# A fused eight-stage kernel: batch-norm statistics moved behind the maxima, a stage barrier taken out, and the last router's transposes issued two products later

## The chip, the cores and the metric

The kernel runs on the 8 cores of one Trainium2 chip. Each core has TensorE (PE in the rows), VectorE (DVE), ScalarE (ACT), GpSimd (POOL) and SyncE (SP), which run on their own and meet at semaphores. The metric is the device time of the slowest core in microseconds. A profile is of one execution; its rows are of core 0, the slowest one.

## The reference

`x` is (4, 128, 32, 32). The network is a local attention over 5x5 windows, a non-local block with a batch norm, a causal attention over 1024 tokens, a mixture of 8 experts, a Mamba-like scan and a second mixture of 8 experts. Cut to the part that the change touches:

```python
theta = conv1x1(x, theta_w, theta_b); phi = maxpool(conv1x1(x, phi_w, phi_b)); g = maxpool(conv1x1(x, g_w, g_b))
attn = softmax(theta^T phi, axis=-1)                  # 1024 queries, 256 keys, 4 images
wy = conv1x1(attn @ g, W_w, W_b)
wy = (wy - mean(wy)) * rsqrt(var(wy) + 1e-5) * gamma + beta   # over all 4 images
x = wy + x
t = tokens(x); t = t + attention(layernorm(t)) ...
# second mixture: router logits -> top 2 -> weights w[token, expert]; out = sum_e w[:, e] * (gelu(t W1[e] + b1) W2[e] + b2)
```

Because the batch norm's mean and variance are over all four images, every core computes the non-local block for all of them and only then goes on with its own image; the last mixture is computed for the core's own half of the tokens.

## The kernel before

Each engine has its own instruction stream, written out by hand as one function per stage; a semaphore count is waited for where data crosses engines. Between some stages stands `end_stage(eng, k)`: each of PE, DVE, ACT and POOL drains, adds one to `stage_end`, and waits until all four have.

**Stage 2**, the non-local block, goes over `NT = 8` tiles of 512 queries. For tile u the work is, in the order in which it depends on each other, with the letters used from here on:

- S(u), TensorE `scores(u)`: 8 products into two PSUM banks (`ps<-pg,th` and `ps<-phi_low,th`, L736).
- M(u), VectorE `maxima(u)`: the row maxima (`negmax<-ps`, L1393).
- E(u), ScalarE `exps(u)`: 4 exponentials with row sums (`prob<-ps,negmax`, L1926).
- R(u), VectorE `invert(u)`: reciprocal of the sums (`rsum<-sum`, L1398).
- N(u), GpSimd: 4 scalings (`prob<-prob,rsum`, L2280).
- T(u), TensorE `transposes(u)`: 8 transposes into two banks (L746).
- C(u), VectorE, and A(u), ScalarE, `copy_probT(u)`: the two halves copied out (`prob1T<-ps`, L1403 and L1932).
- P(u), TensorE `weighted(u)`: 2 products, recorded as 4 instructions (`ps<-prob1T,gT`, L754). It needs C(u) and A(u).
- W(u), ScalarE `copy_wy(u)`: the result out of PSUM (`WY<-ps,wb`, L1937).
- B(u), VectorE `stats(u)`: its batch-norm statistics (`bst<-WY`, L1407).

TensorE's stream is, for each u, S(u+1), P(u-1), T(u). VectorE's is, for each n, M(n+1), R(n+1), C(n), B(n-2). ScalarE's is E(n+1), W(n-1), A(n). Behind the loop TensorE issues 20 products that nothing reads (`idle(20, 0)`, L722), VectorE aggregates the statistics, ScalarE takes the root (`bstd`, L1953), VectorE makes scale and shift, ScalarE applies them to WY in two halves (L1957), and VectorE adds them to X in 8 pieces of 128 columns (`XO<-X,WY`, L1438). After the barrier the layer norm's first products over XO follow, one for each half of 512 columns (`ps<-XO,centre`, L792), and behind it stage 3, the causal attention.

**The last stage**, `experts2`, has 32 steps j (8 experts e, 4 blocks f each). up(j) is three products (`xl/xh` with `moe_w1`), down(j) three more (`moe_hl/moe_hh` with `moe_w2`); ScalarE makes two GELU passes for each j between them (`moe_h`, `moe_hh`, L2110 and L2112) and VectorE one subtraction. The router's weights are ready on VectorE as rows for each token; TensorE turns them (`turn_weights`, L917), ScalarE copies them out (`moe_wT<-ps`, L2073), and `spread(e)` (L990) multiplies them by a selector, which must be done before expert e's output is weighed. TensorE issues six ups, the turn, then waits for ScalarE's copy and goes on with spread(0) and down(0), down(1), up(6), down(2), up(7), spread(1), down(3). ScalarE's copy stands behind its fourth pair of GELU passes:

```python
for j in range(m.steps):
    up(j)
    if j == 3:
        copy_weights(m, 0)
```

Of the kernel before, what the change touches and what calls it, by code (L numbers as in the profile page):

```python
# [25 lines left out]
NT = T // TT  # L26
# [66 lines left out]
def build(nc, A, out):  # L93
    ctx = ExitStack()
    with ctx:
        def sem(name):
            return ctx.enter_context(nc.semaphore(name))
# [209 lines left out]
        def in_parts(pe, dst, wh, wl, xh, xl, start=True, stop=True):  # L307
# [89 lines left out]
            "mean_mm", "sq_done", "var_mm", "std_done", "xn_done", "xh_done"))  # L397
        centre_ready = sem("centre_ready")
        rstd_ready, rb_mm, rms_std, rms_ready, rms_mm = (sem(n) for n in (
# [36 lines left out]
        def end_stage(eng, k, meanwhile=None):  # L436


            eng.drain().then_inc(stage_end, 1)
            if meanwhile:  # L440
                meanwhile()
            eng.wait_ge(stage_end, ENGINES * (k + 1))
# [83 lines left out]
        def _(sp):  # L526
# [22 lines left out]

            sp.wait_ge(stage_end, ENGINES * 3)  # L550
            load(MAMBA, W_STAGE5)
# [13 lines left out]
        def _(pe):  # L565
# [159 lines left out]
            def stage2(k):  # L725
# [52 lines left out]
                idle(20, 0)  # L778
                end_stage(pe, k)

            def norm(c, k, src, cols, rms=False, moe=None):
# [7 lines left out]
                if moe:  # L789
                    wait_loaded(pe, MOE1 if moe is moe1 else MOE2)  # L790
                for i, x in enumerate(cols):
                    pe.matmul(ps[:, i, :], centre[:], src[:, x], start=True, stop=True).then_inc(mean_mm, 1)  # L792
                for i in range(len(cols)):
# [180 lines left out]
            def experts2(m, k):  # L974
# [28 lines left out]
                for j in range(EARLY2):  # L1003
                    up(j)
                pe.wait_ge(wp_ready, 2)
                turn_weights(m, 0)
                pe.wait_ge(wT_out, moe1.tiles + 1)
                for j in range(m.steps):
                    if j >= EARLY2:
                        up(j)  # L1010
                    if j % fc == fc - 1:
                        spread(j // fc)
                    if j >= DOWN_LAG:
                        down(j - DOWN_LAG)
# [246 lines left out]

            stage1()
            stage2(0)
            norm(0, 1, XO, BOTH)
            stage3(2)
            norm(1, None, XO, BOTH, moe=moe1)
            experts1(moe1, 3)
            norm(2, None, XO, BOTH, rms=True)
            stage5(None)
            experts2(moe2, 4)  # L1270

        @block.vector
        def _(dve):
# [113 lines left out]
            def stage2(k):  # L1387
# [28 lines left out]
                for n in range(NT + 2):  # L1416
                    if n + 1 < NT:
                        maxima(n + 1)
                        invert(n + 1)
                    if n < NT:  # L1420
                        copy_probT(n)
                    if n >= 2:
                        ins = stats(n - 2)

# [8 lines left out]
                for i in range(NB):  # L1433
                    dve.wait_ge(bn_out, i * P // TT + 1)
                    x = slice(i * P, (i + 1) * P)
                    hf, part, at = i // 4, i // 2 % 2, slice(i % 2 * P, (i % 2 + 1) * P)
                    blocks = "p (j x y) -> p j x y"
                    dve.tensor_tensor(XO[:, x].rearrange("p (y j x) -> p j x y", y=BS, x=BS),  # L1438
                                            X[:, x].rearrange(blocks, y=BS, x=BS),
                                            WY[:, 0, part, hf, at].rearrange(blocks, y=BS, x=BS), ALU.add)  # L1440
                end_stage(dve, k)

# [360 lines left out]

            stage1()
            stage2(0)
            norm(0, 1, XO, BOTH, XN)
            stage3(2)
            norm(1, None, XO, BOTH, XN, moe=moe1)
            experts1(moe1, 3)
            norm(2, None, XO, BOTH, xr, rms=True)  # L1810
            stage5(None)
            experts2(moe2, 4)

        @block.scalar
        def _(act):
# [103 lines left out]
            def stage2(k):  # L1919
# [25 lines left out]
                for n in range(NT + 1):  # L1945
                    if n + 1 < NT:
                        exps(n + 1)
                    if n >= 1:
                        copy_wy(n - 1)
                    if n < NT:  # L1950
                        copy_probT(n)
                act.wait_ge(bn_ready, 1)
                act.activation(bstd[:], bmv[:, 1:2], ACT.Sqrt, bias=eps5[:]).then_inc(bstd_ready, 1)  # L1953
                act.wait_ge(bn_ready, 2)
                for hf in range(2):
                    wy = WY[:, 0, :, hf, :]
                    act.activation(wy, wy, ACT.Identity, bias=bshift[:], scale=bscale[:]).then_inc(bn_out, 1)  # L1957
                end_stage(act, k)

# [141 lines left out]
            def experts2(m, k):  # L2101
# [17 lines left out]
                for j in range(m.steps):  # L2119
                    up(j)  # L2120
                    if j == 3:
                        copy_weights(m, 0)
                    if j % fc == fc - 1 and j // fc >= 1:
                        copy_spread(j // fc - 1)
# [94 lines left out]

            stage1()  # L2220
            stage2(0)
            norm(0, 1, XO, BOTH)
            stage3(2)
            norm(1, None, XO, BOTH, moe=moe1)
            experts1(moe1, 3)
            norm(2, None, XO, BOTH, rms=True)
            stage5(None)
            experts2(moe2, 4)

        @block.gpsimd  # L2230
        def _(pool):
# [40 lines left out]
            def stage2(k):  # L2272
# [3 lines left out]
                for u in range(NT):  # L2276
# [4 lines left out]
                    ins.then_inc(p1_norm, 1)  # L2281
                end_stage(pool, k)

# [92 lines left out]
            stage1()  # L2376
            stage2(0)
            norm(1)
            stage3(2)
            experts1(moe1, 3)  # L2380
            stage5(None)
            experts2(moe2, 4)

# [85 lines left out]
```

## Time and profile before

| | |
|---|---|
| median of 3 runs | 585.5 us (584.25 to 585.64) |
| the profiled execution's own time | 584.59 us |
| its span, slowest core (core 0) | 582.8 us; the other cores 578.5 to 581.2 us |
| TensorE busy | 534.4 us, 92% of the span |
| stage 2's loop, core 0 | about 190 to 226.5 us of the span |
| the last mixture, core 0 | about 529 us to the end |

The span runs from the first to the last instruction of a core; 1.8 us of the profiled execution's time lie outside it. Times inside the profile are counted from the span's start.

### The profile page before, as it was taken

What the parts mean: (1) busy time and instruction counts of PE and PEld (TensorE: products, weight loads), DVE (VectorE), ACT (ScalarE), POOL (GpSimd) and SP (SyncE); (2) the same over time, 40 slices, a digit from 0 to 9 for tenths busy, and PEclk for the clock granted to TensorE, in tenths of its full rate; (3) what the DMA queues carried; (4) which work ended last, traced back from release to release, by engine and by line L of the source; (5) the groups of instructions that cost most, each with busy time, mean ns of one, the idle gap of its engine ahead of it and who ended that gap; (6) DMA issues with size and microseconds to landing.
All of it is one profiled execution on the core that took longest, in us unless ns stands there. A gap on an engine that the chain in (4) does not pass through costs nothing.

```text
span 582.8 us, 11540 instructions; the slowest of 8 cores (578.5 to 582.8 us)
## 1 busy us (share of the span) xinstructions
PE 534.4 (92%) x4316; PEld 421.3 (72%) x4346; DVE 397.8 (68%) x765; ACT 379.7 (65%) x825; POOL 195.7 (34%) x249
## 2 busy tenths in 40 slices
PE   3788999999998987999999999999999799898997
PEld 2677888888864553677788888888666488466885
DVE  3568798898964454576778666766366877647665
ACT  4357788778775565666767666556465566447996
POOL 3334565465632431022323322232552003600223
PEclk9979999999999899999999999999989899997999
DMA  8600000000000000000000000020291000000000
GB/s 202 216 1 3 1 3 3 2 2 2 3 6 9 5 1 1 0 2 1 1 2 2 1 0 1 1 76 0 79 267 42 0 2 1 1 1 1 1 1 18
DMA packets 7546, 14.02 MB, mean 24 GB/s; under 512 B 3948, under 2 KB 5700, under 8 KB 7108
## 3 DMA queue, kind: packets, MB, share of 16 engines
q1 hardware_dynamic: 7492, 13.29, 7.8%
q8 instruction: 35, 0.57, 0.4%
q14 instruction: 19, 0.16, 0.1%
HBM read 12.76 MB, written 0.26 MB: 22 GB/s over the span
## 4 chain that ended last, share of the span: by engine, by line
PE 64%; issue 10%; POOL 9%; ACT 8%; DVE 6%; DMA 1%; SPq 1%; PEld 1%; PEldq 1%; DVEq 0%; ACTq 0%; POOLq 0%
PE ps L309 11%; PE ps L310 10%; PE ps L311 10%; PE ps L873 6%; PE ps L676 3%; POOL qm L2244 3%; POOL prob L2252 3%; PE ps L642 3%; PE ps L663 2%; PE ps L754 2%; PE ps L653 2%; DMA wmaskf<-in_wmask 1%; ACT prob L1926 1%; PE ps L578 1%; PE ps L792 1%
## 5 line engine op out<-in xcount | busy, mean ns | idle before, releaser
L2306 POOL TENSOR_SCALAR prob<-prob,rsum 128x128 f32<-128x128 f32 (+3 forms) x64 | 47.9, 748 | 135.9 <-DVE rsum L1513 135.9
L305 DVE TENSOR_TENSOR pTl<-ps,pTh 128x512 fp32r<-128x512 f32 (+2 forms) x96 | 50.3, 552 | 48.1 <-ACT pTh L2049 48.0
L1876 ACT ACTIVATE od<-ps 32x256 f32<-32x256 f32 x128 | 47.9, 374 | 33.1 <-PE ps L676 32.0
L2049 ACT ACTIVATE pTh<-ps 128x512 fp32r<-128x512 f32 (+2 forms) x96 | 43.6, 489 | 26.2 <-PE ps L873 25.0
L2252 POOL TENSOR_TENSOR prob<-prob,sum 128x512 f32<-128x512 f32 x32 | 34.4, 1075 | 71.0 <-DVE sum L1349 71.0
L2040 ACT ACTIVATE prob<-ps,nmax 128x128 f32<-128x128 f32 (+3 forms) x64 | 47.5, 742 | 8.4 <-DVE nmax L1506 8.0
L1506 DVE TENSOR_REDUCE nmax<-ps 128x1 f32<-128x128 f32 (+3 forms) x64 | 47.9, 748 | 0.2 <-PE ps L863 0.2
L305 DVE TENSOR_TENSOR moe_hl<-moe_h,moe_hh 128x512 fp32r<-128x512 f32 x48 | 35.7, 746 | 16.5 <-ACT moe_hh L2112 14.6
L873 PE MATMUL ps<-ident,prob 128*128 128x128 f32 x288 | 43.1, 277 | 0.9 <-POOL prob L2306 0.8
L642 PE MATMUL ps<-k,qm 64*64 64x64 f32 x1024 | 38.3, 227 | 4.6 <-POOL qm L2244 0.4
L642 PEld LDWEIGHTS ps<-k,qm 64*64 64x64 f32 x1024 | 33.8, 140 | 11.5 <-issue 11.5
L873 PEld LDWEIGHTS ps<-ident,prob 128*128 128x128 f32 x288 | 33.2, 141 | 10.2 <-POOL prob L2306 6.5
L309 PE MATMUL ps<-pTl,vh 128*128 128x512 f32 (+1 forms) x96 | 37.5, 391 | 1.1 <-DVE pTl L305 1.1
L2244 POOL TENSOR_TENSOR qm<-q,hmask 128x512 f32<-128x512 f32 x32 | 33.9, 1061 | 13.4 <-ACT q L1851 9.0
L676 PE MATMUL ps<-probT,vw 64*128 64x128 f32 x512 | 38.1, 289 | 0.1
L309 PE MATMUL ps<-xl,qh 128*128 128x512 f32 (+2 forms) x96 | 37.5, 391 | 0.0
L676 PEld LDWEIGHTS ps<-probT,vw 64*128 64x128 f32 x512 | 32.1, 191 | 4.8 <-issue 2.3
L663 PE MATMUL ps<-w,xband 128*128 128x128 f32 x256 | 35.2, 282 | 0.0
L1340 DVE TENSOR_REDUCE max<-ps 128x8 f32<-128x512 f32 x32 | 21.9, 685 | 18.1 <-PE ps L642 17.6
L310 PE MATMUL ps<-xh,ql 128*128 128x512 f32 (+2 forms) x96 | 33.3, 347 | 0.0
L311 PE MATMUL ps<-pTh,vh 128*128 128x512 f32 (+1 forms) x96 | 33.3, 347 | 0.0
L311 PE MATMUL ps<-xh,qh 128*128 128x512 f32 (+2 forms) x96 | 33.3, 347 | 0.0
(351 smaller groups left out, 1443.6 us busy)
## 6 DMA issues: line engine op xcount, KB each, us to landing
moe_w<-in_moe_w SPq DMA_DIRECT2D x2, 2048.0 KB, 12.9
X<-in_x SPq DMA_DIRECT2D x4, 512.0 KB, 9.1
wqkvT<-in_wqkv SPq DMA_DIRECT2D x1, 1536.0 KB, 10.8
moe_w<-in_moe_w SPq DMA_DIRECT2D x2, 512.0 KB
wmaskf<-in_wmask SPq DMA_DIRECT2D x1, 768.0 KB, 7.1
cwb<-in_cwb SPq DMA_DIRECT2D x1, 640.0 KB, 5.1
self<-in_sel SPq DMA_DIRECT2D x1, 512.0 KB, 6.4
wproj<-in_wproj SPq DMA_DIRECT2D x1, 512.0 KB, 10.5
```

The lines of the kernel that those rows point to most:

```text
L305: return eng.tensor_tensor(dst, whole, high.bitcast(F32), ALU.subtract)
L309: pe.matmul(dst, wh, xl, start=start, stop=False)
L310: pe.matmul(dst, wl, xh, start=False, stop=False)
L311: return pe.matmul(dst, wh, xh, start=False, stop=stop)
L642: mm = pe.matmul(ps[half, n % 2, s * KB:(s + 1) * KB].rearrange("p (x y) -> p x y", y=WIN), qm[half, n % 2, j, :, :].rearrange("p h q -> p ...
L676: mm = pe.matmul(ps[:, 4 + u, m * P:(m + 1) * P], vw[keys, n % 2, m, :], probT[keys, n % 2, m, :], start=True, stop=True)
L873: mm = pe.transpose(ps[:, 4 + bank, m * P:(m + 1) * P], prob_keys(s, first + m, 1), ident[:])
L1506: dve.tensor_reduce(nmax2[:, s % 8:s % 8 + 1], banks.rearrange("p b k -> p (b k)")[:, 0:(t + 1) * P], AX.X, ALU.max, negate=True).then_inc ...
L1876: ins = act.activation(od[r, n % 2, :, :, :].rearrange("p h s q -> p s h q"), own, ACT.Copy)
L2244: pool.tensor_tensor(qm[:, n % 2, :, :, :], q.unsqueeze(2).broadcast_to([P, NB, H0 // 2, QB]), hmask[:].unsqueeze(1).unsqueeze(3).broadcas ...
L2252: pool.tensor_tensor(pr, pr, sum0[:, n % 2, :].unsqueeze(2).broadcast_to([P, NB, KB]), ALU.mult)\
L2306: pool.tensor_scalar(pr, pr, rsum2[:, s % 4:s % 4 + 1], 1.0, ALU.mult, ALU.mult).then_inc(nm_done, 1)
```

## The change

Five edits go together.

1. VectorE in stage 2: B(n-2) stands directly behind M(n+1), ahead of R(n+1) and C(n).
2. ScalarE in stage 2: A(n) stands ahead of W(n-1). Behind the loop a root of a constant is taken (`early_sqrt`) ahead of the wait for the aggregated statistics.
3. The barrier behind stage 2 is gone on all four engines. In its place VectorE counts `bn_added` after each 4 of its 8 adds, and the layer norm's first product of each half waits for its own count. Later barriers are renumbered; SyncE's wait for the stage behind the attention is renumbered with them and names the same point.
4. TensorE in the last stage: down(0), down(1) and up(6) come ahead of the turn, and down(2) and up(7) come between the turn and the wait; spread(0) then stands directly ahead of spread(1).
5. ScalarE in the last stage: the copy of the turned weights stands behind the seventh pair of GELU passes (j = 6), no longer behind the fourth.

```diff
@@ TensorE, stage2 and norm
                 idle(20, 0)
-                end_stage(pe, k)
...
                 for i, x in enumerate(cols):
+                    if c == 0:
+                        pe.wait_ge(bn_added, i + 1)
                     pe.matmul(ps[:, i, :], centre[:], src[:, x], start=True, stop=True).then_inc(mean_mm, 1)
@@ TensorE, experts2
                 for j in range(EARLY2):
                     up(j)
-                pe.wait_ge(wp_ready, 2)
-                turn_weights(m, 0)
-                pe.wait_ge(wT_out, moe1.tiles + 1)
                 for j in range(m.steps):
                     if j >= EARLY2:
                         up(j)
-                    if j % fc == fc - 1:
+                    if j == EARLY2:
+                        pe.wait_ge(wp_ready, 2)
+                        turn_weights(m, 0)
+                    if j == EARLY2 + 1:
+                        pe.wait_ge(wT_out, moe1.tiles + 1)
+                        spread(0)
+                    if j >= EARLY2 and j % fc == fc - 1:
                         spread(j // fc)
@@ VectorE, stage2
                 for n in range(NT + 2):
                     if n + 1 < NT:
                         maxima(n + 1)
+                    if n >= 2:
+                        ins = stats(n - 2)
+                    if n + 1 < NT:
                         invert(n + 1)
                     if n < NT:
                         copy_probT(n)
-                    if n >= 2:
-                        ins = stats(n - 2)
...
+                    if i % 4 == 3:
+                        ins.then_inc(bn_added, 1)
-                end_stage(dve, k)
@@ ScalarE, stage2
                     if n + 1 < NT:
                         exps(n + 1)
+                    if n < NT:
+                        copy_probT(n)
                     if n >= 1:
                         copy_wy(n - 1)
-                    if n < NT:
-                        copy_probT(n)
+                early_sqrt()
                 act.wait_ge(bn_ready, 1)
...
-                end_stage(act, k)
@@ ScalarE, experts2
-                    if j == 3:
+                    if j == EARLY2:
                         copy_weights(m, 0)
@@ GpSimd, stage2
-                end_stage(pool, k)
```

How VectorE's stream stands inside stage 2's loop, one turn and the start of the next, before:

```order
L1393 TENSOR_REDUCE negmax<-ps 128x4 [waits f_exp,f_mm]
L1398 RECIPROCAL rsum<-sum 128x4 [waits p1_norm,f_exp]
L1403 COPY prob1T<-ps 128x512 [waits wy_mm,t1_mm]
L1407 BN_STATS bst<-WY 128x6 [waits wy_out]
L1393 TENSOR_REDUCE negmax<-ps 128x4 [waits f_exp,f_mm]
```

and the same turn in the changed kernel:

```order
L1397 TENSOR_REDUCE negmax<-ps 128x4 [waits f_exp,f_mm]
L1411 BN_STATS bst<-WY 128x6 [waits wy_out]
L1402 RECIPROCAL rsum<-sum 128x4 [waits p1_norm,f_exp]
L1407 COPY prob1T<-ps 128x512 [waits wy_mm,t1_mm]
L1397 TENSOR_REDUCE negmax<-ps 128x4 [waits f_exp,f_mm]
```

The statistics moved from between the copy and the next maxima to between the maxima and the reciprocal, which waits for ScalarE's exponentials.

On TensorE, in the last stage, from the last product of up(5) on, before (`moe_rows` are the router's weights, `moe_w2h` marks a down, `moe_w1h` an up):

```order
L311 MATMUL ps<-xh,moe_w1h 128x512
L917 MATMUL ps<-identb,moe_rows 128x128 [waits wp_ready]
L917 MATMUL ps<-identb,moe_rows 128x128 x3
L990 MATMUL ps<-moe_wT,sel 128x512 [waits wT_out]
L309 MATMUL ps<-moe_hl,moe_w2h 128x512 [waits h_out,wl_out]
```

and in the changed kernel, from the last product of up(6) on:

```order
L311 MATMUL ps<-xh,moe_w1h 128x512
L918 MATMUL ps<-identb,moe_rows 128x128 [waits wp_ready]
L918 MATMUL ps<-identb,moe_rows 128x128 x3
L309 MATMUL ps<-moe_hl,moe_w2h 128x512 [waits h_out]
L310 MATMUL ps<-moe_hh,moe_w2l 128x512
L311 MATMUL ps<-moe_hh,moe_w2h 128x512
L309 MATMUL ps<-xl,moe_w1h 128x512 [waits g_out]
L310 MATMUL ps<-xh,moe_w1l 128x512
L311 MATMUL ps<-xh,moe_w1h 128x512
L991 MATMUL ps<-moe_wT,sel 128x512 [waits wT_out]
L991 MATMUL ps<-moe_wT,sel 128x512
L309 MATMUL ps<-moe_hl,moe_w2h 128x512 [waits h_out]
```

The wait for ScalarE's copy (`wT_out`) stood directly behind the turn; now down(2) and up(7) stand between them, and both spreads are behind the wait.

ScalarE's stream around that copy, in the changed kernel: three pairs of GELU passes that followed the copy now stand ahead of it, the last of them here.

```order
L2116 ACTIVATE moe_h<-ps,moe_b 128x512 [waits h_out,up_mm]
L2118 ACTIVATE moe_hh<-ps,moe_b 128x512 [waits dn_mm]
L2079 ACTIVATE moe_wT<-ps 128x512 [waits wT_mm]
L2116 ACTIVATE moe_h<-ps,moe_b 128x512 [waits h_out,up_mm]
L2118 ACTIVATE moe_hh<-ps,moe_b 128x512 [waits dn_mm]
L2123 ACTIVATE moe_cb<-ps 128x512 [waits cb_mm]
```

## Rows read from the trace of the kernel before

**Rows 1.** The page: head, and part 4, the chain that ended last.

```profile
span 582.8 us, 11540 instructions; the slowest of 8 cores (578.5 to 582.8 us)
...
PE 64%; issue 10%; POOL 9%; ACT 8%; DVE 6%; DMA 1%; SPq 1%; PEld 1%; PEldq 1%; DVEq 0%; ACTq 0%; POOLq 0%
```

**Rows 2.** Windows of core 0: busy us and granted clock.

```profile
core 0: us, PE busy (x) PEld busy (x) DVE busy (x) ACT busy (x) POOL busy (x), PEclk, DMA share, GB/s
...
203.00:221.00 18.00, 14.62 (x72) 8.53 (x72) 10.01 (x17) 12.01 (x41) 7.39 (x17) 1.00 0.00 0
...
534.70:536.50 1.80, 0.44 (x5) 0.23 (x4) 1.80 (x4) 1.80 (x5) 0.00 (x0) 1.00 0.00 0
```

**Rows 3.** Timeline, stage 2, one turn: start, length, engine, line, [idle before <-releaser].

```profile
206.49 0.18 DVE L1398 RECIPROCAL rsum<-sum 128x4 f32<-128x4 f32 x1 [2.00 <-ACT prob L1926]
206.59 0.68 DVE L1403 COPY prob1T<-ps 128x512 f32<-128x512 f32 x1
...
206.91 0.61 ACT L1932 ACTIVATE prob1T<-ps 128x512 f32<-128x512 f32 x1
207.18 0.68 DVE L1407 BATCH_NORM_STATS2 bst<-WY 128x6 f32<-128x512 f32 x1
...
207.58 1.98 PE L754 MATMUL ps<-prob1T,gT 128*128 128x512 f32 x4 [0.57 <-ACT prob1T L1932]
207.78 1.21 DVE L1393 TENSOR_REDUCE negmax<-ps 128x4 f32<-128x1024 f32 x1
```

**Rows 4.** Timeline, stage 2, the turns that hold no statistics yet.

```profile
194.04 0.66 DVE L1403 COPY prob1T<-ps 128x512 f32<-128x512 f32 x1
...
194.61 1.21 DVE L1393 TENSOR_REDUCE negmax<-ps 128x4 f32<-128x1024 f32 x1
...
194.84 1.95 PE L754 MATMUL ps<-prob1T,gT 128*128 128x512 f32 x4 [0.45 <-DVE prob1T L1403]
...
197.92 0.66 DVE L1403 COPY prob1T<-ps 128x512 f32<-128x512 f32 x1
...
198.78 1.23 DVE L1393 TENSOR_REDUCE negmax<-ps 128x4 f32<-128x1024 f32 x1 [0.20 <-PE ps L736]
```

**Rows 5.** Timeline, stage 2, from M(7) to the layer norm's first product.

```profile
216.76 1.21 DVE L1393 TENSOR_REDUCE negmax<-ps 128x4 f32<-128x1024 f32 x1
...
221.05 1.98 PE L754 MATMUL ps<-prob1T,gT 128*128 128x512 f32 x4 [1.63 <-ACT prob1T L1932]
...
227.44 1.28 ACT L1953 ACT_TABLE_LOAD   x1
...
228.73 0.29 ACT L1953 ACTIVATE bstd<-bmv,eps 128x1 f32<-128x1 f32 x1
...
230.69 1.94 DVE L1438 TENSOR_TENSOR XO<-X,WY 128x128 f32<-128x128 f32 x8 [0.88 <-ACT WY L1957]
232.71 1.98 PE L792 MATMUL ps<-XO,centre 128*128 128x512 f32 x4 [1.70 <-DVEq L439]
```

**Rows 6.** Timeline of ScalarE: two small activations, one behind the other.

```profile
497.86 0.28 ACT L2197 ACTIVATE sums<-ps 128x128 f32<-128x128 f32 x1
498.03 1.02 ACT L2165 ACTIVATE le<-ps 128x1024 f32<-128x1024 f32 x1
```

**Rows 7.** Timeline, last mixture: the turn, the copy, the two spreads.

```profile
534.75 0.40 PE L917 MATMUL ps<-identb,moe_rows 128*128 128x128 bf16 x4
...
535.26 0.73 ACT L2112 ACTIVATE moe_hh<-ps,moe_b 128x512 fp32r<-128x512 f32 x1
...
535.83 0.65 ACT L2073 ACTIVATE moe_wT<-ps 128x512 fp32r<-128x512 bf16 x1
...
536.52 0.50 PE L990 MATMUL ps<-moe_wT,sel 128*128 128x512 f32 x1 [1.38 <-ACT moe_wT L2073]
...
540.33 0.40 PE L990 MATMUL ps<-moe_wT,sel 128*128 128x512 f32 x1
...
540.56 0.39 PE L309 MATMUL ps<-moe_hl,moe_w2h 128*128 128x512 f32 x1
```

More of the change, by code:

```diff
@@ L397, in build @@
             "mean_mm", "sq_done", "var_mm", "std_done", "xn_done", "xh_done"))
-        centre_ready = sem("centre_ready")
+        centre_ready, bn_added = sem("centre_ready"), sem("bn_added")
         rstd_ready, rb_mm, rms_std, rms_ready, rms_mm = (sem(n) for n in (
@@ L548, in _ @@
             load(MOE1, moe1.loads())
-            sp.wait_ge(stage_end, ENGINES * 3)
+            sp.wait_ge(stage_end, ENGINES * 2)
             load(MAMBA, W_STAGE5)
@@ L1262, in _ @@
             stage1()
-            stage2(0)
-            norm(0, 1, XO, BOTH)
-            stage3(2)
+            stage2(None)
+            norm(0, 0, XO, BOTH)
+            stage3(1)
             norm(1, None, XO, BOTH, moe=moe1)
-            experts1(moe1, 3)
+            experts1(moe1, 2)
             norm(2, None, XO, BOTH, rms=True)
             stage5(None)
-            experts2(moe2, 4)
+            experts2(moe2, 3)
         @block.vector
@@ L1437, in stage2 @@
                     blocks = "p (j x y) -> p j x y"
-                    dve.tensor_tensor(XO[:, x].rearrange("p (y j x) -> p j x y", y=BS, x=BS),
+                    ins = dve.tensor_tensor(XO[:, x].rearrange("p (y j x) -> p j x y", y=BS, x=BS),
                                             X[:, x].rearrange(blocks, y=BS, x=BS),
                                             WY[:, 0, part, hf, at].rearrange(blocks, y=BS, x=BS), ALU.add)
-                end_stage(dve, k)
+                    if i % 4 == 3:
+                        ins.then_inc(bn_added, 1)
             def norm(c, k, src, cols, dst, rms=False, moe=None):
@@ L1804, in _ @@
             stage1()
-            stage2(0)
-            norm(0, 1, XO, BOTH, XN)
-            stage3(2)
+            stage2(None)
+            norm(0, 0, XO, BOTH, XN)
+            stage3(1)
             norm(1, None, XO, BOTH, XN, moe=moe1)
-            experts1(moe1, 3)
+            experts1(moe1, 2)
             norm(2, None, XO, BOTH, xr, rms=True)
             stage5(None)
-            experts2(moe2, 4)
+            experts2(moe2, 3)
         @block.scalar
@@ L2220, in _ @@
             stage1()
-            stage2(0)
-            norm(0, 1, XO, BOTH)
-            stage3(2)
+            stage2(None)
+            norm(0, 0, XO, BOTH)
+            stage3(1)
             norm(1, None, XO, BOTH, moe=moe1)
-            experts1(moe1, 3)
+            experts1(moe1, 2)
             norm(2, None, XO, BOTH, rms=True)
             stage5(None)
-            experts2(moe2, 4)
+            experts2(moe2, 3)
         @block.gpsimd
@@ L2376, in _ @@
             stage1()
[L2377 to L2380, printed above, removed]
+            stage2(None)
+            norm(0)
+            stage3(1)
+            experts1(moe1, 2)
             stage5(None)
-            experts2(moe2, 4)
+            experts2(moe2, 3)
 def kernel(**inputs):
```

## The prediction, made before the changed kernel ran

> **What bounds the kernel now.** The page's head and its part 4, the chain that ended last, come first [rows 1]: 64% of the chain is TensorE, 9% GpSimd, 8% ScalarE, 6% VectorE, 10% issue. Work hands over between engines all along the span, so a microsecond counts only where the engine that it is taken from ends a wait of the next. The reader should then look at the two places that are edited, in the timeline.
>
> In stage 2 the windows show TensorE busy for 14.62 of 18.00 us at a granted clock of 1.00, the upper level of 2.4 GHz [rows 2]: it waits about a fifth of the time, and not for its clock. What it waits for is a ring between VectorE and ScalarE. VectorE makes the maxima, waits 2.00 us for ScalarE's four exponentials, then takes the reciprocal, the copy and the statistics, and only then the next maxima [rows 3]. Nothing in that ring runs beside anything else in it. Its period in the last four turns is (216.76 - 198.78) / 4 = 4.50 us [rows 4, 5]; between M(2) and M(3), where no statistics stand yet, it is 198.78 - 194.61 = 4.17 us [rows 4].
>
> Behind the loop everything is one chain: last W, statistics, aggregate, root, scale, apply, 8 adds in 1.94 us, and the layer norm's first product 0.08 us behind the last add (230.69 + 1.94 = 232.63, product at 232.71) [rows 5].
>
> In the last stage TensorE turns the router's weights at 534.75 and then waits 1.38 us for ScalarE's copy, which starts at 535.83 behind the GELU passes queued ahead of it [rows 7].
>
> **Statistics behind the maxima.** B(n-2) takes 207.18 + 0.68 - 207.27 = 0.59 us of the ring, since the copy ended at 206.59 + 0.68 = 207.27 and the pipelined start hides the rest [rows 3]. In its new place VectorE would sit idle for 2.00 us anyway, so it is hidden as long as it ends within that. It needs W(n-2), which ScalarE finishes before it starts the exponentials that the reciprocal waits for, so the statistics cannot be late to the ring: that cover can't go. Without the 0.59 the ring alone would turn in 4.50 - 0.59 = 3.91 us.
>
> But then TensorE comes next. P(n-1) waits for C(n-1); behind it stand T(n) and S(n+2), for which M(n+2) waits. From the start of P(0) to that of M(3) are 198.78 - 194.84 = 3.94 us, and that M is the one whose row names TensorE as what ended its wait [rows 4]. From the start of an M to the end of its C are 197.92 + 0.66 - 194.61 = 3.97 us, and from the end of C to P 194.84 - (194.04 + 0.66) = 0.14 us [rows 4]. This loop takes two turns: (3.94 + 3.97 + 0.14) / 2 = 4.03 us each, slower than 3.91, so it sets the new period. The bounds are 3.91 (VectorE's ring alone) and 4.17 (the turn seen without statistics). Four periods change: 4 x (4.50 - 4.03) = 1.88 us; between the bounds 1.3 to 2.4.
>
> GpSimd's scaling stays inside this. Four instructions take 4 x 7.39 / 17 = 1.74 us [rows 2]. R(n) starts 1.21 + 2.00 = 3.2 us behind M(n) [rows 3], so N(n) ends near 5.3 with the hand-over. T(n) stands behind P(n-1), which starts 3.97 + 0.14 = 4.11 us behind M(n) and holds TensorE for some 1.8, so T(n) starts near 5.9. That is 0.6 us of slack.
>
> **The two copies of ScalarE.** A(n) ended at 206.91 + 0.61 = 207.52, later than C(n) at 207.27, and P started at 207.58 behind it [rows 3]. With A ahead of W it starts about 0.6 us earlier and ends before C. Inside the loop that is already in the 4.03, where P is taken behind C. At the loop's end it counts once: from M(7) to P(6) were 221.05 - 216.76 = 4.29 us [rows 5], and will be 3.97 + 0.14 = 4.11. Gain 0.18 us. W(n-1) comes 0.5 us later, and nothing but B waits for it soon: in the loop B has its 2 us, and at the end W(6) runs beside T(7)'s copies and P(7), ahead of W(7).
>
> **The early root.** The table load of the root stands at 227.44, directly behind the last W, and ends at 228.72, and the root follows at 228.73 [rows 5]: the automatic load was already ahead of the wait. So `early_sqrt` brings the load no earlier and puts one tiny activation ahead of the root. Two small activations start 498.03 - 497.86 = 0.17 us apart [rows 6]. Bounds: 0, if the aggregate came later than the load (it doesn't), and the row's own 0.28. I take a loss of 0.15.
>
> **The barrier.** TensorE got past it 0.08 us behind the last add, so the barrier itself costs next to nothing; what costs is that the first half's product waits for the second half's adds. With `bn_added` it can start behind 4 of 8 adds: 1.94 / 2 = 0.97 us earlier. The second half's product follows about 0.96 us later in TensorE's order (4 recorded instructions in 1.98 us [rows 5]), just when the last add ends. So the whole layer norm, a chain of square, variance, root and spread, moves up by 0.97. Lower bound 0.5, if the counted adds run slower or the second product is late; upper 1.05 with the 0.08 gone too.
>
> The Trainium skill (VectorE: DVE Perf Modes, section The DRAIN you can't avoid) says that a semaphore on a Vector instruction adds nothing, since the pipe empties behind every instruction anyway. By it the two counts are free, as I take them; the 8 adds here have none between them, so no row shows it.
>
> **The turn two products later.** At first sight 1.38 us of TensorE's wait are filled with down(0), down(1), up(6), down(2) and up(7). But ScalarE's copy moves too, from behind its fourth pair of GELU passes to behind its seventh: six passes of 535.83 - 535.26 = 0.57 us, so it starts at 535.83 + 3.42 = 539.25 and ends 0.65 later at 539.90 [rows 7]. TensorE, from 534.75 on: the five triples take 0.69 us each, of which 540.56 - 536.52 = 4.04 us before hold five, and two spreads of together 0.57 (the second is 540.56 - 540.33 = 0.23) [rows 7]. With 0.3 for the turn it comes to the wait at 534.75 + 3.47 + 0.3 = 538.5, and waits until 539.94: about 1.4 us again. Then two spreads, and down(3) starts at 539.94 + 0.57 = 540.51, against 540.56. Gain 0.05 us: the wait is moved, not removed. ScalarE runs ahead by about half a microsecond after that, but TensorE is the one waited for from here on. Bounds: -0.2 and +1.38.
>
> **The sum.** -1.88 - 0.18 + 0.15 - 0.97 - 0.05 = -2.93 us, all of it on one chain, and everything behind it, SyncE's loads of the later weights too, is released by events that move along. The profiled execution took 584.59 us, 1.8 around its span; less 2.93 that is 581.7. The median of the runs is 0.9 above it, which gives 582.6. I say 582.3, between them.
>
> **Rivals.**
>
> *A, only part of the gain (the loop's period stays near 4.17, or the norm gains half).* For it: with the slack of 0.6 us at GpSimd and of a few tenths at T's copies, several engines now sit close to the period, and small waits can add up. Against: M(3) shows the limit with TensorE named. Sum: -1.3 - 0.18 + 0.28 - 0.5 = -1.7 us, 583.8 against the median. This is the case of no measurable difference.
>
> *B, TensorE's wait in the last stage does go.* For it: 1.38 us in the row, and 3.5 us of other work put into it. Against: the order of ScalarE's stream, six GELU passes ahead of the copy. It would hold only if ScalarE ran well ahead there, and it is busy 1.80 of 1.80 us [rows 2]. Sum: -2.93 - 1.33 = -4.3 us, 581.2 from the median and 580.3 from the profiled execution.
>
> *C, slower: TensorE's clock falls.* In the last stage TensorE now meets its wait in the midst of its products, and in stage 2 its mix of products and transposes is closer packed. At half clock every microsecond of TensorE's work that was bound by it takes two. To use up 2.93 us it would have to run 5.9 us at 1.2 GHz where it now runs at 2.4, and for slower by 0.3% some 9.4 us. Against it: the granted clock was 1.00 over 203 to 221 with waits of 0.57 us in each turn, and 1.00 in the window that holds the 1.38 us wait [rows 2, 3]. Taken at 10 us of half clock it gives 585.5 - 2.93 + 5 = 587.6 us.
>
> The Trainium skill (TensorE: Matmul & The Clock Gate, Part 4: PE-mode transpose) says that transposes do not count as busy for the clock gate as other products do. By that rule stage 2, with 8 transposes among its 20 products for each tile, could fall to 1.2 GHz, which is case C; the window at 1.00, with the same 8 in it, speaks against it.
>
> **How the numbers follow.** 0.3% of 585.5 is 1.75 us, about what a measurement of this kernel can tell from no change. The forecast (-2.3 to -3.5) has 0.62, A 0.22, B 0.08, C 0.05, and 0.03 is left for what I don't see. The forecast and B are faster by more than 0.3%, save where the run-to-run spread (584.25 to 585.64, 1.4 us) hides it, and part of A is too: faster 0.72, same 0.22, slower 0.06. The range reaches from B, 580.3, to the upper end of A with the spread on top, 584.9.
>
> **What would show it.** Right: M to M in stage 2 at 4.0 us from the fourth tile on; statistics inside ScalarE's exponentials, with R's idle time near 1.4 instead of 2.00; P's wait ended by VectorE's copy; M's by TensorE's scores; a warm-up root between table load and `bstd`; the norm's first product at the fourth add and 1.0 us closer to the first; and in the last stage a wait of about 1.4 us for `moe_wT` ahead of two spreads standing together. Wrong: a period near 4.2 or 3.9, a gap between the two norm products, a wait for `moe_wT` much shorter than 1.4, or a granted clock under 1.00 in 196 to 250 or 532 to 545 us.

## The result, and the profile after

| | before | after |
|---|---|---|
| median of 5 runs each, taken in turn | 585.5 us | 580.42 us |
| ratio, 95% interval | | 0.9919 [0.9897, 0.9940] |
| span of the profiled execution, slowest core | 582.8 us | 578.7 us |
| median span of the two dies' cores | 579.6 and 580.7 us | 575.5 and 576.5 us |
| mean granted clock of TensorE, by die | 0.981, 0.981 | 0.988, 0.988 |

Faster by 0.8%, 5.1 us between these medians; the forecast was 582.3. One of the five runs after, 643.63 us, had four cores at a mean granted clock of 0.83 to 0.88, and such executions are outside every comparison here. A repeat in another call, both kernels on one chip, gave 580.22 against 583.87 us, 0.9921 [0.9896, 0.9945]: 3.65 us. In that call and another one the kernel before had medians of 583.87 and 583.9 us, so the 585.5 of the first comparison, from which the forecast started, was itself 1.6 us high.

The slowest core of one execution is a poor ruler for single terms. A better one is each stretch of the program, taken on all 8 cores of each profile:

| stretch (letters as before) | before | after | forecast |
|---|---|---|---|
| start of the span to M(3) | 195.70 to 198.78, mean 197.29 | 195.69 to 198.55, mean 196.93 | |
| M to M, mean from M(3) to M(7) | 4.50 | 4.02 | 4.03 |
| M(7) to P(6) | 4.29 | 4.10 | 4.11 |
| P(6) to the aggregate | 7.13 | 7.10 | |
| aggregate to first add | 2.51 | 2.60 | 2.66 |
| first add to the norm's first product | 2.03 | 1.21 | 1.06 |
| that product to stage 3's first product | 8.53 | 8.50 | |
| **M(3) to stage 3, in all** | **42.47** | **39.57** | **39.59** |
| stage 3 to the second layer norm | 175.01 | 175.02 | |
| second to third norm (first mixture) | 47.96 to 49.16, mean 48.54 | 47.95 to 50.12, mean 48.26 | |
| third norm to the last mixture's first GELU pass | 64.93 to 65.86, mean 65.53 | 64.71 to 65.36, mean 64.83 | |
| its first part, third norm to the router's own norm | 55.98 | 55.76 | |
| its second part, router's own norm to that pass | 8.96 to 9.88, mean 9.55 | 8.96 to 9.61, mean 9.08 | |
| that pass to down(3) | 9.31 | 9.31 | 9.26 |
| down(3) to the end | 42.22 | 42.24 | |

A norm is counted here from its first product. The rows with one number hold within 0.05 us on all 8 cores, the one from stage 3 to the second norm within 0.1. Those with a range don't: from the start to M(3), from the second to the third norm, and from the router's own norm to the GELU pass. No edited code lies in the last two. Nor do the edits explain the first: the first product of stage 2, ahead of all of them, already came at 162.0 to 165.1 us before and 161.4 to 164.3 after, and M(2) to M(3) took 4.17 us in both.

Stage 2 after, one turn and the next, from the timeline of core 5, the slowest (start, length, engine, line, idle time and its releaser):

```profile
197.70 1.22 DVE L1397 TENSOR_REDUCE negmax<-ps 128x4 f32<-128x1024 f32 x1 [0.20 <-PE ps L736]
...
200.77 0.60 ACT L1938 ACTIVATE prob1T<-ps 128x512 f32<-128x512 f32 x1
200.93 0.18 DVE L1402 RECIPROCAL rsum<-sum 128x4 f32<-128x4 f32 x1 [1.40 <-ACT prob L1932]
201.02 0.68 DVE L1407 COPY prob1T<-ps 128x512 f32<-128x512 f32 x1
...
201.25 0.71 ACT L1943 ACTIVATE WY<-ps,wb 128x512 f32<-128x512 f32 x1
201.61 1.22 DVE L1397 TENSOR_REDUCE negmax<-ps 128x4 f32<-128x1024 f32 x1
...
201.80 1.95 PE L754 MATMUL ps<-prob1T,gT 128*128 128x512 f32 x4 [0.25 <-issue]
202.74 0.68 DVE L1411 BATCH_NORM_STATS2 bst<-WY 128x6 f32<-128x512 f32 x1
...
213.77 1.23 DVE L1397 TENSOR_REDUCE negmax<-ps 128x4 f32<-128x1024 f32 x1
...
217.87 1.96 PE L754 MATMUL ps<-prob1T,gT 128*128 128x512 f32 x4 [1.31 <-ACT prob1T L1938]
```

Set against [rows 3]: the statistics (202.74) stand between maxima and reciprocal, and R's idle time is 1.40 instead of 2.00. A (ends at 201.37) now comes before C (ends at 201.70), and P starts 0.10 behind C. The period is (213.77 - 197.70) / 4 = 4.02, and M(7) to P(6) is 217.87 - 213.77 = 4.10. It alternates, 3.91 from 197.70 to 201.61, where VectorE's ring is the limit, then 4.13, where TensorE is: two turns of 8.04 us, the two-turn loop of the prediction.

The end of stage 2 after, on the same core, to be set against [rows 5]:

```profile
224.22 1.28 ACT L1923 ACT_TABLE_LOAD   x1
224.97 0.37 DVE L1431 BATCH_NORM_AGGREGATE bmv<-bst 128x2 f32<-128x48 f32 x1
...
225.52 0.20 ACT L1923 ACTIVATE warm<-eps 128x1 f32<-128x1 f32 x1
225.63 0.28 ACT L1960 ACTIVATE bstd<-bmv,eps 128x1 f32<-128x1 f32 x1
...
227.56 1.96 DVE L1443 TENSOR_TENSOR XO<-X,WY 128x128 f32<-128x128 f32 x8 [0.88 <-ACT WY L1964]
228.77 1.95 PE L793 MATMUL ps<-XO,centre 128*128 128x512 f32 x4 [0.97 <-DVE XO L1443]
```

The aggregate was ready at 225.34, before the table load ended at 225.50, so the warm-up root only adds a place in the queue. The eight adds overlap, and so the fourth does not end at half of their 1.96 us. A window cut around its end shows the fourth and the fifth, and the view of the line shows how long one is (shortest, median, longest in ns):

```profile
228.24 0.60 DVE L1443 TENSOR_TENSOR XO<-X,WY 128x128 f32<-128x128 f32 x2
L1443 DVE TENSOR_TENSOR XO<-X,WY x8: 380/390/400, 227.6 to 229.1; 128x128 f32<-128x128 f32 x8
```

The fourth starts at 228.24 and ends at 228.62, and the norm's first product follows 0.15 later. On all 8 cores it is 0.15, and behind the barrier it was 0.09 from the end of the last add (0.08 by the rounded figures of [rows 5]).

The last mixture after, core 5, to be set against [rows 7]:

```profile
527.13 0.69 ACT L2116 ACTIVATE moe_h<-ps,moe_b 128x512 f32<-128x512 f32 x1
...
532.74 0.40 PE L918 MATMUL ps<-identb,moe_rows 128*128 128x128 bf16 x4
...
535.12 0.69 ACT L2079 ACTIVATE moe_wT<-ps 128x512 fp32r<-128x512 bf16 x1
...
535.87 0.73 PE L991 MATMUL ps<-moe_wT,sel 128*128 128x512 f32 x2 [1.28 <-ACT moe_wT L2079]
536.44 0.39 PE L309 MATMUL ps<-moe_hl,moe_w2h 128*128 128x512 f32 x1
```

The copy starts 7.99 us behind the first GELU pass (4.57 before, so the forecast's 3.42 later), the turn's result is 2 us old by then, and TensorE waits 1.28 us for it ahead of two spreads. down(3) starts at 9.31, as before.

The clock kept to its upper level where the new code runs, on all 8 cores from 196 to 250 and from 532 to 545 us. Here is core 5 (busy time of each engine, granted clock, DMA share, GB/s):

```profile
core 5: us, PE busy (x) PEld busy (x) DVE busy (x) ACT busy (x) POOL busy (x), PEclk, DMA share, GB/s
196.00:203.00 7.00, 6.75 (x37) 4.02 (x36) 4.66 (x8) 4.91 (x17) 3.64 (x8) 1.00 0.01 2
203.00:212.00 9.00, 8.75 (x46) 5.12 (x45) 5.52 (x9) 6.96 (x25) 3.71 (x9) 1.00 0.00 1
...
531.00:545.00 14.00, 12.72 (x59) 9.87 (x58) 9.22 (x14) 13.06 (x23) 1.80 (x1) 1.00 0.00 1
```

### The profile page after: what moved, and what is told of

It reads as the page before. It is cut to its first block, busy times and chain, and to the rows that moved or that the text cites. A ratio compares the mean times of both kernels' runs of the same rounds, so it can differ in the third digit from the quotient of the medians.

```text
span 578.7 us, 11565 instructions; the slowest of 8 cores (574.5 to 578.7 us)
## 1 busy us (share of the span) xinstructions
PE 533.0 (92%) x4346; PEld 415.5 (72%) x4346; DVE 398.3 (69%) x765; ACT 380.0 (66%) x826; POOL 195.2 (34%) x249
## 4 chain that ended last, share of the span: by engine, by line
PE 76%; DVE 8%; ACT 7%; issue 3%; POOL 1%; DMA 1%; SPq 1%; PEld 1%; PEldq 1%; ACTq 0%; DVEq 0%; POOLq 0%
PE ps L309 11%; PE ps L310 10%; PE ps L311 10%; PE ps L676 6%; PE ps L874 6%; PE ps L642 5%; PE ps L663 4%; PE ps L653 3%; PE ps L754 2%; PE ps L611 1%; DMA wmaskf<-in_wmask 1%; PE ps L639 1%; PE ps L736 1%; PE ps L618 1%; PE ps L578 1%
## 5 line engine op out<-in xcount | busy, mean ns | idle before, releaser
L642 PEld LDWEIGHTS ps<-k,qm 64*64 64x64 f32 x1024 | 32.4, 135 | 11.3 <-issue 11.3
L642 PE MATMUL ps<-k,qm 64*64 64x64 f32 x1024 | 36.8, 221 | 0.0
```

Of the source, the lines that this page charges most:

```text
L642: mm = pe.matmul(ps[half, n % 2, s * KB:(s + 1) * KB].rearrange("p (x y) -> p x y", y=WIN), qm[half, n % 2, j, :, :].rearrange("p h q -> p ...
```

## The experiments

Three kernels did one part each.

**Statistics alone** (`stats_only`): the kernel before with this edit.

```diff
                         maxima(n + 1)
+                    if n >= 2:
+                        ins = stats(n - 2)
+                    if n + 1 < NT:
                         invert(n + 1)
                     if n < NT:
                         copy_probT(n)
-                    if n >= 2:
-                        ins = stats(n - 2)
```

> The kernel before with the first edit alone: the statistics stand directly behind the maxima on VectorE; ScalarE's order, the barrier and the last stage are as before. Theory (the 0.59 us leaves the VectorE ring, then TensorE's loop sets the period, and here the weighted product still waits for ScalarE's copy behind copy_wy, 0.17 us later than for VectorE's): period in stage 2 near 4.1 us in place of 4.50, so 1.5 us off four periods, M(7) to P(6) still about 4.3, everything behind as before. Whole time -1.5 us. Rival (the time fell by 5 us because VectorE's order gave more than the sum said): period under 4.0 and -2.5 us or more.

Measured over 5 rounds: 583.47 against 583.9 us, 0.9988 [0.9965, 1.0010]. The whole time was expected to fall by 1.5 us, and its median does not show that; the mean of the 8 cores' spans over the executions compared fell by 1.3 us, from 580.0 to 578.7. The stretches are plainer: period 4.14, M(7) to P(6) 4.31, M(3) to stage 3 41.06 us on all 8 cores, 1.41 less. The rest of the way to 4.02 belongs to ScalarE, as core 0 shows (same columns):

```profile
203.26 0.70 ACT L1938 ACTIVATE WY<-ps,wb 128x512 f32<-128x512 f32 x1
203.50 0.68 DVE L1403 COPY prob1T<-ps 128x512 f32<-128x512 f32 x1
203.82 0.61 ACT L1933 ACTIVATE prob1T<-ps 128x512 f32<-128x512 f32 x1
...
204.49 1.98 PE L754 MATMUL ps<-prob1T,gT 128*128 128x512 f32 x4 [0.17 <-ACT prob1T L1933]
```

With W ahead of A, the copy A ends at 204.43, 0.25 behind C, and P waits for it in every turn. No run has the swap of A and W alone, but between this kernel and the changed one nothing else differs inside the loop. So the swap, on top of the statistics, is worth 4 x (4.14 - 4.02) = 0.48 in the loop and 4.31 - 4.10 = 0.21 at its end: 0.69 us. Its own paragraph in the forecast has 0.18; the larger part of it was booked under the statistics.

**Barrier alone** (`barrier_only`): the barrier behind stage 2 out and the two counts in; statistics, A and W, the early root and the last stage as before.

```diff
-                end_stage(pe, k)
...
+                    if c == 0:
+                        pe.wait_ge(bn_added, i + 1)
...
+                    if i % 4 == 3:
+                        ins.then_inc(bn_added, 1)
```

> The kernel before with the third edit alone: no barrier behind stage 2, the layer norm's two first products wait for 4 of the 8 adds each. Theory: first add to first product 1.2 us in place of 2.0, the loop's period stays 4.50, whole time -0.8 us. Rival (the barrier itself held something that other engines needed, so that its removal is the missing 2 us of the result): the stretch from the add to stage 3 or the attention behind it shorter by 1.5 us or more, whole time -2.5 us or more.

Measured: 582.95 against 583.9 us, 0.9984 [0.9958, 1.0010]; first add to product 1.20, period still 4.50, M(3) to stage 3 41.62 us, 0.84 less, and the attention behind it as long as before (175.02). The mean of the cores' spans fell by 1.2 us, to 578.8; the last experiment below explains 0.22 us of it. Core 0:

```profile
227.99 1.96 DVE L1439 TENSOR_TENSOR XO<-X,WY 128x128 f32<-128x128 f32 x8 [0.88 <-ACT WY L1959]
229.16 0.30 PEld L793 LDWEIGHTS ps<-XO,centre 128*128 128x128 f32 x2 [1.34 <-issue]
229.19 1.96 PE L793 MATMUL ps<-XO,centre 128*128 128x512 f32 x4 [0.88 <-DVE XO L1439]
230.00 0.32 PEld L793 LDWEIGHTS ps<-XO,centre 128*128 128x128 f32 x2 [0.54 <-DVE XO L1439]
```

The fourth add ends 1.06 us behind the start of the first, at 229.05, and the first product starts 0.15 later; the second half's weights are loaded at 230.00, 0.05 behind the last add. In the kernel before the fourth add ended 0.88 us ahead of the last. Those 0.88 less the longer hand-over (0.15 in place of 0.09) are the 0.82 of the table. The 8 adds take 1.96 us with the counts and 1.94 without, in the mean of the 8 cores, so two counts cost 0.02 us at most. The Trainium skill (VectorE: DVE Perf Modes, section The DRAIN you can't avoid) says that a semaphore behind each instruction costs nothing extra; the trace agrees to those 0.02 us.

**Last stage alone** (`last_only`): the kernel before, with the turn behind up(6) and the copy at `EARLY2`.

```diff
-                pe.wait_ge(wp_ready, 2)
-                turn_weights(m, 0)
-                pe.wait_ge(wT_out, moe1.tiles + 1)
...
+                    if j == EARLY2:
+                        pe.wait_ge(wp_ready, 2)
+                        turn_weights(m, 0)
+                    if j == EARLY2 + 1:
+                        pe.wait_ge(wT_out, moe1.tiles + 1)
+                        spread(0)
...
-                    if j == 3:
+                    if j == EARLY2:
                         copy_weights(m, 0)
```

> The kernel before with the fourth and fifth edits alone, those of the last stage. Theory: from the first GELU pass to down(3) 9.31 us as before, TensorE's wait for the turned weights about as long as before, only later; whole time within 0.3 us. Rival (the missing 2 us of the result come from here): that stretch, or the stretch behind down(3), shorter by 1 us or more, whole time -1 to -2 us.

Measured: 583.29 against 583.9 us, 0.9988 [0.9967, 1.0009]; first GELU pass to down(3) 9.31 or 9.32 us on seven cores, with a wait of 0.85 to 1.29 us, and down(3) to the end 42.21 to 42.39. The eighth, core 5, took 9.65 us with a wait of 0.15; its granted clock was 0.50 from 527 to 531 us, behind its first GELU pass at 528.15. The edit is worth nothing by itself, and the next run says why.

**The copy two steps sooner** (`copy_sooner`): the changed kernel, ScalarE's copy at `j == 4` instead of `j == EARLY2`.

> The changed kernel with ScalarE's copy of the turned weights behind its fifth pair of GELU passes (j = 4) in place of the seventh; TensorE's order as changed. Theory (what TensorE waits for is ScalarE's place in its queue): TensorE does not wait for the copy any more, first GELU pass to down(3) about 7.9 us in place of 9.3, whole time 1.2 to 1.4 us under the changed kernel, 6 us under the kernel before if the 2 us more than forecast are there again. Rival (ScalarE is the bound of this stretch, since it then has to wait for the turn ahead of its GELU passes): down(3) waits for the GELU of its own step in place of the weights, stretch 8.8 us or more, gain under 0.5 us.

Measured: 578.74 against 583.9 us, 0.9909 [0.9875, 0.9944]; first GELU pass to down(3) 7.99 to 8.01 on five cores (7.89 to 8.55 on all, mean 8.08), 1.2 to 1.3 less, and 42.19 to 42.40 behind it (mean 42.26, before 42.22). Core 2:

```profile
528.17 0.40 PE L918 MATMUL ps<-identb,moe_rows 128*128 128x128 bf16 x4
528.37 0.48 PE L309 MATMUL ps<-moe_hl,moe_w2h 128*128 128x512 f32 x1
528.60 0.60 ACT L2079 ACTIVATE moe_wT<-ps 128x512 fp32r<-128x512 bf16 x1 [0.41 <-PE ps L918]
...
529.85 0.62 PE L991 MATMUL ps<-moe_wT,sel 128*128 128x512 f32 x2
```

The copy now waits 0.41 us for the turn, and TensorE has work in between and waits for nothing. So with TensorE's new order the wait was ScalarE's queue alone, and the 1.3 us are real once it goes. No run moves the copy with TensorE's order left as it was, where the wait stands directly behind the turn; what the new order adds to the sooner copy is not shown.

**The change again** (`after_again`) gave the same stretches (period 4.02, M(3) to stage 3 39.58, first GELU pass to down(3) 9.31) and 3.65 us in the whole.

> The changed kernel once more, beside more runs of the kernel before on one chip. Theory (the code gives 2.9 us in stage 2 and 0.2 us behind it; the rest of the first result's 5.1 us was the spread of the runs and of the cores' clocks): the same stretches to 0.05 us, from M(3) to stage 3 39.57 us on each core, and the whole 3 to 4 us under the kernel before. Rival (there is a further steady gain of 2 us): 5 us under it again.

**Without the early root** (`no_root`): the line `early_sqrt()` out.

> The changed kernel without the early root of a constant. Theory: the aggregate to the first add takes 2.50 us in place of 2.60, nothing else moves, whole time within 0.3% of the changed kernel and 0.1 us less in the stretches. Rival (the early root does bring the table load forward): that stretch 1 us longer.

Measured: 580.49 against 583.87 us, 0.9934 [0.9910, 0.9958]; aggregate to first add 2.51, M(3) to stage 3 39.49. On core 0 the root follows the load (223.50) at once:

```profile
222.22 1.28 ACT L1959 ACT_TABLE_LOAD   x1
222.96 0.37 DVE L1431 BATCH_NORM_AGGREGATE bmv<-bst 128x2 f32<-128x48 f32 x1
223.51 0.29 ACT L1959 ACTIVATE bstd<-bmv,eps 128x1 f32<-128x1 f32 x1
```

The early root costs 0.09 us and brings nothing.

**Three more statistics a turn** (`more_stats`): the changed kernel with three extra `bn_stats` into a spare tile behind each B of the loop, to fill VectorE's wait.

> The changed kernel with three further statistics instructions of the same tile behind the one of each of the five turns n = 2 to 6, written to a spare tile that nothing reads. Theory (the statistics stand in ScalarE's shadow, of which 1.40 us are left over): three times 0.6 us is 0.4 us more than is left, so VectorE's ring takes the place of TensorE's loop: period near 4.3 us in place of 4.02, M(3) to M(7) 1.2 us longer, the reciprocal waits for nothing, whole time +1.5 us. Rival (each instruction on VectorE counts in the ring wherever it stands): period 4.02 + 1.8 = 5.8 us, whole time +7 us or more.

Measured: 582.43 against 583.87 us, 0.9972 [0.9947, 0.9997]; period 4.17, M(7) to P(6) 4.35, M(3) to stage 3 40.43, 0.86 more; the expectation had 1.2 for the four periods and 1.5 for the whole time. Core 0:

```profile
195.31 1.22 DVE L1398 TENSOR_REDUCE negmax<-ps 128x4 f32<-128x1024 f32 x1 [0.20 <-PE ps L737]
196.46 0.68 DVE L1412 BATCH_NORM_STATS2 bst<-WY 128x6 f32<-128x512 f32 x1
197.06 1.86 DVE L1428 BATCH_NORM_STATS2 spare_st<-WY 128x6 f32<-128x512 f32 x3
198.83 0.17 DVE L1403 RECIPROCAL rsum<-sum 128x4 f32<-128x4 f32 x1
198.91 0.67 DVE L1408 COPY prob1T<-ps 128x512 f32<-128x512 f32 x1
199.48 1.22 DVE L1398 TENSOR_REDUCE negmax<-ps 128x4 f32<-128x1024 f32 x1
```

R comes 3.52 us behind M instead of 3.23 and waits for nothing: VectorE is full, its own ring is 4.17, and that is the period. VectorE's wait holds the statistics and not quite 1.4 us more. My 4.3 was too much because it added the 0.3 to TensorE's 4.02; it goes on the ring's 3.9, which has slack to TensorE's loop first.

**Both repairs** (`both`): the copy at `j == 4` and no early root.

> The changed kernel with ScalarE's copy of the turned weights at j = 4 and without the early root, as the best version that the runs so far point to. Theory: 1.32 us less from the first GELU pass to down(3), 0.1 us less from aggregate to first add; whole time 1.4 us under the changed kernel and 4.5 to 5 us under the kernel before. Rival (the gain in the last stage is given back before the end): the stretch from down(3) to the end longer by 1 us.

Measured: 579.4 against 583.87 us, 0.9907 [0.9878, 0.9936]; M(3) to stage 3 39.49, first GELU pass to down(3) 7.86 to 8.29, mean 8.02. By the stretches it is the fastest version here, 1.4 us under the changed kernel; the whole times (579.4 and 580.2) can just not tell the two apart.

**A shift that no edit explains.** The least time from the third norm to the first GELU pass was 64.93 us in the kernels with stage 2's barrier and 64.70 in those without, `barrier_only` among them, though the code there is the same. The difference lies ahead of the router's own norm, 55.98 against 55.76 us on all 8 cores. What differed was when ScalarE's first square starts: 1.50 or 1.22 us behind the norm's product, the same on every core of a kernel. Four kernels put idle drain instructions into ScalarE's stream: two and eight into the kernel before and two into the changed one, ahead of the second norm, where ScalarE waits anyway; and one into the changed kernel at the place of the removed barrier.

```diff
+            for pad in range(2):
+                act.drain()
             norm(1, None, XO, BOTH, moe=moe1)
```

> The kernel before with two idle drain instructions more in ScalarE's stream, behind stage 3's barrier, where ScalarE waits anyway. In the third layer norm ScalarE's first square starts 1.50 us behind the norm's first product in every kernel with the stage 2 barrier and 1.22 without. Theory 1, only the place in ScalarE's stream decides that: some of these padded kernels show 1.22 where theirs showed 1.50 or the reverse. Theory 2, it belongs to the barrier: this one stays at 1.50, and third norm to first GELU pass stays 64.93 at the least.

> The kernel before with eight such instructions more. Theory 1: a shift of eight places is likelier to cross whatever edge there is, so 1.22 here if not with two. Theory 2: 1.50 and 64.93 as before.

> The changed kernel with two drain instructions more at the same place, which gives ScalarE's stream about the length that it had with the stage 2 barrier (its drain and its wait). Theory 1: the first square of the third norm starts 1.50 behind the product again and the stretch is 64.93 at the least. Theory 2: 1.22 and 64.70 as in the changed kernel.

> The changed kernel with one drain instruction on ScalarE at the place of the removed barrier, without its wait. Theory 1 leaves it open (one place is less than the shift between the two kernels). Theory 2: 1.22 and 64.70. Either way stage 2 itself should stay as it is, 39.57 us from the third tile's maxima to stage 3's first product.

Measured, the least over 8 cores: 64.71 and 64.70 us for the two of before, 64.92 and 64.93 for the two of after. Both swap. Core 0 of `pad2`, then of `after_pad2`:

```profile
463.27 1.98 PE L792 MATMUL ps<-XO,centre 128*128 128x512 f32 x4
464.48 0.60 ACT L1964 ACTIVATE sq<-ps 128x512 f32<-128x512 f32 x1 [1.31 <-PE ps L792]
```

```profile
458.04 1.98 PE L793 MATMUL ps<-XO,centre 128*128 128x512 f32 x4
459.54 1.12 ACT L1970 ACTIVATE sq<-ps 128x512 f32<-128x512 f32 x2 [1.66 <-PE ps L793]
```

1.21 us from product to square in the first, 1.50 in the second. Instructions that do nothing, some 50 us ahead, decide it, with the barrier and without, so the barrier itself does not. What is left is how many instructions stand ahead in ScalarE's stream: a single drain at the place of the removed barrier gave the 0.22 us back, and any other edit ahead of it may do so too. By what mechanism the place tells, no run shows. The times of these single runs were 582.98 and 583.61 us (before padded), 579.19 and 579.64 (after padded), beside 586.37 for the kernel before, one run too: within the spread of single runs, and stage 2 was 42.47 and 39.57 us as without padding.

## Why the prediction was right, and where it was not

- **Statistics behind the maxima**: the mechanism held. The period is 4.02 against 4.03, and the two-turn loop through TensorE shows in the alternation of 3.91 and 4.13. Together with the swap of A and W, 4 x 0.48 + 0.19 = 2.1 us against 1.88 + 0.18. How it was shared out was off by more than any other term: the statistics alone give 1.41 us, not 1.88, and the swap 0.69, not 0.18. With the old order of A and W, P waits for A 0.25 us behind C, and the forecast's 4.03 takes P behind C. It was right for the sum and is no measure of either edit.
- **Early root**: right in sign, sized too large, 0.09 against 0.15. Two tiny activations on [128, 1] stand 0.11 us apart (225.52 and 225.63); the pair in [rows 6] was of larger ones.
- **Barrier**: in the changed kernel the term that missed most, 0.82 against 0.97. The forecast took half of 1.94 us for the second four adds, but adds that overlap leave 0.88 behind the end of the fourth. And it kept the barrier's short hand-over to TensorE for a count in the midst of the adds: 0.09 us before, 0.15 now. It stayed within the step's bounds, 0.5 to 1.05.
- **Turn two products later**: held. The wait moved, 1.28 us on the slowest core (0.67 to 1.28 on the 8) against 1.4, and down(3) did not move: 0.00 against -0.05.
- **The sum** was -2.93, and the stretches give -2.89 for stage 2 and 0.00 for the last stage. That it is so close is in part luck: the root's miss (0.06) and the barrier's (0.15) have opposite signs, 0.05 more came from the loop and its end, and the 0.03 each behind P(6) and behind the norm's product were in no term.
- **The range** was 580.3 to 584.9, and the 580.42 lies 0.1 us inside its lower end. That end came from rival B, which did not happen; the wait for `moe_wT` is still there. The terms account for 2.9 us of the 5.1 in that comparison, and that the rest did not carry the time out of the range is luck too.
- **The whole** moved by more than the sum: 3.65 us in the repeat on one chip, and over the executions of both there the mean of the 8 cores' spans fell from 580.1 to 576.4. 0.22 of it is ScalarE's shift. About 0.5 is left. In the first pair of profiles the mean span fell by 4.19 us: 2.89 in stage 2, 0.22 the shift, 0.36 ahead of M(3), 0.28 between the second and the third norm and 0.47 between the router's own norm and the GELU pass; the other stretches together grew by 0.05. The last of these is TensorE's clock. Here is that stretch, cut to its ends, on two cores of the kernel before:

```profile
core 0: us, PE busy (x) PEld busy (x) DVE busy (x) ACT busy (x) POOL busy (x), PEclk, DMA share, GB/s
521.37:531.25 9.88, 8.63 (x37) 6.86 (x36) 5.89 (x21) 5.29 (x11) 0.00 (x0) 0.69 0.01 2
core 1: us, PE busy (x) PEld busy (x) DVE busy (x) ACT busy (x) POOL busy (x), PEclk, DMA share, GB/s
519.07:528.03 8.96, 7.30 (x38) 5.58 (x37) 5.89 (x21) 5.29 (x12) 0.00 (x0) 0.90 0.01 2
```

A mean of 0.69 over 9.88 us is 6.1 us at the lower level, where the clock is half, and 0.90 over 8.96 is 1.8. In the 14 profiles, 112 cores in all, the stretch took 8.95 to 8.97 us on the 59 cores that had at most 2.9 us of it at the lower level, and 9.00 to 9.88 on the 53 that had 4.2 us or more. Between the second and the third norm it was 47.95 to 48.00 on the 52 cores with no time at the lower level, and 47.94 to 50.16 on the 60 with some. The 0.36 us ahead of M(3) are not pinned down.

The changed kernel does have less of the lower level. In the call of the repeat the mean granted clock of the 8 cores was 0.983 over 16 executions of the kernel before (0.980 to 0.986) and 0.987 over 6 of the changed one (0.985 to 0.991). The three kernels with one part each had 0.983, beside 0.982 for the kernel before in their call, and the other variants of the changed kernel 0.984 or 0.985. Why the change makes the lower level rarer, and which edits it takes, no run here shows. Of the first comparison's 5.1 us, then, 3.1 are shown to come from the edits; the high median that it started from is another part.
- **Rivals.** A fell: no stretch gave half. B fell for this kernel, and for the reason given, six GELU passes ahead of the copy; `copy_sooner` shows it true for a copy two steps sooner. C fell: the granted clock was 1.00 on all 8 cores in 196 to 250 and 532 to 545, with 8 transposes among stage 2's 20 products for each tile and TensorE busier than before (8.75 of 9.00 us against 14.62 of 18.00). The Trainium skill (TensorE: Matmul & The Clock Gate, Part 4: PE-mode transpose) says that transposes do not count as busy as other products do; in this mix that did not cost stage 2 its clock, and what transposes would do by themselves no run here shows.

## What to carry to other kernels

Work that hangs on nothing near it belongs in the wait that an engine has in the middle of a ring; the gain then ends where the next loop through another engine begins, so work that loop out (here over two turns) before counting the edit, and look which of two inputs comes last, since moving one alone leaves the other. When an engine waits for a copy, look at the queue of the engine that copies: filling the wait with work while the copy moves back by as much gives nothing (0.00 us), and moving the copy up two steps gave 1.3. Where instructions of one kind overlap, half of them do not end at half of their time: read the end of the one that is waited for. Compare kernels by stretches on every core: 1 us was plain there and lost in the whole time.

## What was not expected of the hardware

- One and the same ScalarE instruction that waits for TensorE starts 1.22 or 1.50 us behind the product: two idle instructions, some 50 us ahead in ScalarE's stream, switched it both ways, and nothing else had changed.
- TensorE's product stood 0.09 us behind the end of VectorE's last add where a barrier over four engines lay between them, but 0.15 behind an add that counts a semaphore with four more adds behind it.
- TensorE's clock fell to its lower level for some microseconds at the same places of the program on some cores and not on others, and a stretch of 8.96 us took up to 9.88 for it; the mean granted clock of whole executions was 0.983 before and 0.987 after.
- The load of ScalarE's function table, 1.28 us, was issued ahead of the wait of the root, with no hint in the code, and the root followed its end by 0.01 us; warming the table directly ahead of that wait costs 0.09 us and saves nothing.
